# One core: table pairs in one load, the first tile's search in halves, new orders, 16 row groups added by VectorE and 4 by TensorE

## The diff under test

The row groups that TensorE adds up are the four of tile 0 alone; VectorE adds up the 16 of tiles 4 to 7, and `add_mlp(4)` opens its accumulator instead of closing one. The down and up rows of a table pair come in one load of 512 KB (4 KB per partition) into a ring of five slots, of which two lie where the gate and up weights were and can be filled before the one-hot matmuls end; silu's output ring goes from two slots to three. The key search of tile 0 runs two heads at a time, with the row indices of each half handed on by themselves. The attention weights come in two loads, keys and values are separate steps, the position bias is loaded ahead of them, and the mask is waited for only by the scores. The orders of all five engines are new. Parts of the diff are left out, among them the rest of the written-out orders.

```diff
 GATHERED = len(GATHER)
 GROUPS = GATHERED * HEADS
 
-BY_PE = 2 * HEADS
+BY_PE = HEADS
+BY_DVE = GATHER[BY_PE // HEADS:]
 STEPS = 2 * DENSE
 
 WSCALE = float(2 ** 14)
 STEP = 16
-RING = 4
+RING = 5
+SILU_RING = 3
 ROW_RING = 3
 
 
 FINISH = [0, 4, 5, 6, 7, 3, 1, 2]
 
 CHOOSE = [0, 1, 4, 2, 3, 5, 6, 7]
+
+PARTS = 2
 
...
+        (gatewT, upwT), (pairs_low,) = shared(
             [("gatewT", [P, DK, INTER], F32), ("upwT", [P, DK, INTER], F32)],
-            [("dT", [P, RING, 2, DK, P], F32)])
-
-        (up_rows, silu_S), (onehot_y, weighted_x, onehot_x) = shared(
-            [("up_rows", [P, RING, 2, D], F32), ("silu_S", [P, 2, WIDTH], F32)],
+            [("pairs_low", [P, 2, 2, 2, D], F32)])
+        (pairs_high, silu_S), (onehot_y, weighted_x, onehot_x) = shared(
+            [("pairs_high", [P, RING - 2, 2, 2, D], F32), ("silu_S", [P, SILU_RING, WIDTH], F32)],
             [("onehot_y", [P, 2, KEYS, STEP], F16), ("weighted_x", [P, 2, 4, 32, STEP], F16),
              ("onehot_x", [P, 2, 32, STEP], F16)])
+
+        def pair(p):
+
+            slot = p % RING
+            return pairs_low[:, slot] if slot < 2 else pairs_high[:, slot - 2]
 
         row_sum = sb("row_sum", [P, 2, D], F32)
         querywT = sb("querywT", [P, DK, D], F32)
...
                 sp.dma_start(tokwT[:, k, :], tok_wT[k]).then_inc(in_w[k], 16)
                 sp.dma_start(xT[:, 0, k, :], x_t[0, :, k, :]).then_inc(in_x[0][k], 16)
-            sp.dma_start(posb[:, :, :], pos_bias).then_inc(in_const, 16)
-            sp.dma_start(attnwT[:, :, :], attn_wT).then_inc(in_attnw, 16)
+                if k == 3:
+                    sp.dma_start(posb[:, :, :], pos_bias).then_inc(in_posb, 16)
+            for i in range(2):
+                sp.dma_start(attnwT[:, i, :, :], attn_wT[i]).then_inc(in_attnw[i], 16)
             sp.dma_start(consts[:, :], constants).then_inc(in_const, 16)
...
-            def load_down(p):
+            def load_pair(p):
                 if p == 0:
                     sp.wait_ge(up_done, 2 * MK)
-                elif p >= RING:
-                    sp.wait_ge(dots_done, 2 * (p - RING) + 2)
-                sp.dma_start(dT[:, p % RING, :, :, :], down_pairs[p]).then_inc(in_dT[p % RING], 16)
...
-                if p == 0:
+                elif p == 2:
                     sp.wait_ge(region_done, 2 * STEPS)
                 elif p >= RING:
                     sp.wait_ge(table_added, 2 * (p - RING) + 2)
-                sp.dma_start(up_rows[:, p % RING, :, :], up_pairs[p]).then_inc(in_up[p % RING], 16)
...
+                sp.dma_start(pair(p), table_pairs[p]).then_inc(in_pair[p % RING], 16)
+
+            load_pair(0)
+            load_pair(1)
+            load_pair(2)
+            load_pair(3)
...
-                    if h == 0 and j == 0:
-                        pool.wait_ge(index_ready, g + 1)
+                    if j == 0 and g == 0 and h % (HEADS // PARTS) == 0:
+                        pool.wait_ge(index_ready, h // (HEADS // PARTS) + 1)
+                    elif j == 0 and g > 0 and h == 0:
+                        pool.wait_ge(index_ready, PARTS + g)
                     if ROW_RING <= n < BY_PE + ROW_RING:
                         pool.wait_ge(diag_used, TOPK * (n - ROW_RING) + j + 1)
...
             gathers(76, 80)
             gathers(80, 84)
+            final_rstd(0)
             gathers(84, 88)
             gathers(88, 92)
+            final_rstd(1)
             gathers(92, 96)
...
-            final_rstd(0)
-            final_rstd(1)
-            final_rstd(2)
...
             def chunk_dots(c):
-                r, i = c // 2 % RING, c % 2
-                pe.wait_ge(in_dT[r], 16 * (c // (2 * RING) + 1))
+                p, i = divmod(c, 2)
+                pe.wait_ge(in_pair[p % RING], 16 * (p // RING + 1))
...
-                if t == GATHER[2]:
+                if t == 4 and t in BY_DVE:
+                    pe.wait_ge(h1T_ready, TILES)
+                elif t == 5:
                     pe.wait_ge(gates_ready, 4 * STEPS)
-                elif t in GATHER[3:]:
-                    pe.wait_ge(added, TOPK * HEADS * (GATHER.index(t) - 3) + 2)
+                elif t in (6, 7):
+                    pe.wait_ge(added, TOPK * HEADS * BY_DVE.index(t - 1) + 2)
                 elif t == FIRST:
                     pe.wait_ge(gates_ready, 4 * STEPS)
                 elif t == LAST - 1:
                     pe.wait_ge(var2_ready, 1)
-                opens = t in GATHER[2:] + [FIRST, LAST - 1]
+                opens = t in BY_DVE + [FIRST, LAST - 1]
                 for q in range(MK):
                     last = pe.matmul(acc(t), mT[:, q, t * P:(t + 1) * P], downwT[:, q, :], start=(opens and q == 0),
...
             similarities(3)
-            attend(6)
+            add_rows(0)
+            add_rows(1)
             turn_probs(7)
-            add_rows(1)
+            turn_h1(6)
...
+            query(6)
+            add_rows(2)
+            add_rows(3)
             hidden_up(1)
+            turn_h1(7)
             hidden_gate(2)
             hidden_up(2)
             hidden_gate(3)
-            add_rows(2)
-            turn_h1(7)
-            similarities(5)
-            add_rows(3)
             hidden_up(3)
             hidden_gate(4)
             hidden_up(4)
             hidden_gate(5)
-            query(6)
             hidden_up(5)
             hidden_gate(6)
             hidden_up(6)
             hidden_gate(7)
             hidden_up(7)
-            add_rows(4)
-            add_mlp(0)
-            add_rows(5)
-            add_rows(6)
-            similarities(6)
...
+            add_mlp(4)
             build(0)
             build(1)
-            add_rows(7)
+            add_mlp(0)
             build(2)
             build(3)
             build(4)
             build(5)
-            add_mlp(4)
+            similarities(6)
+            chunk_dots(0)
+            query(7)
+            add_mlp(1)
             add_mlp(5)
-            add_mlp(1)
-            query(7)
-            chunk_dots(0)
             chunk_dots(1)
+            chunk_dots(2)
+            chunk_dots(3)
+            add_mlp(6)
             add_mlp(2)
             add_mlp(3)
-            similarities(7)
-            chunk_dots(2)
-            chunk_dots(3)
+            chunk_dots(4)
             add_table(0)
             add_table(1)
-            chunk_dots(4)
             chunk_dots(5)
             chunk_dots(6)
             chunk_dots(7)
@@ -703,44 +705,44 @@
             add_table(2)
             add_table(3)
             add_table(4)
+            similarities(7)
             add_table(5)
...
             add_table(6)
             chunk_dots(11)
             chunk_dots(12)
-            chunk_dots(13)
-            chunk_dots(14)
             add_table(7)
             add_table(8)
-            chunk_dots(15)
...
                 act.wait_ge(dots_done, c + 1)
-                if c >= 2:
-                    act.wait_ge(gated, c - 1)
-                act.activation(silu_S[:, c % 2, :], dots_bank[c % 2][:, 0:WIDTH], ACT.Silu).then_inc(silu_S_ready, 1)
+                if c >= SILU_RING:
+                    act.wait_ge(gated, c - SILU_RING + 1)
+                act.activation(silu_S[:, c % SILU_RING, :], dots_bank[c % 2][:, 0:WIDTH], ACT.Silu).then_inc(silu_S_ready, 1)
 
             keys_out(0)
+            keys_out(1)
...
+                n = HEADS // PARTS if t == CHOOSE[0] else HEADS
+                return range(n * part, n * (part + 1))
+
+            def top_keys(t, part):
                 dve.wait_ge(sims_ready, 2 * CHOOSE.index(t) + 2)
-                for s, h in pairs:
-                    last = dve.max(top_val[:, s, h, :], sim(t, s, h))
+                for h in heads_of(t, part):
+                    for s in range(2):
+                        last = dve.max(top_val[:, s, h, :], sim(t, s, h))
                 step(last)
 
-            def key_indices(t):
-                for s, h in pairs:
-                    last = dve.max_index(top_idx[:, s, h, :], top_val[:, s, h, :], sim(t, s, h))
-                last.then_inc(sims_read, 1)
-
-            def top_pairs(t):
+            def key_indices(t, part):
+                for h in heads_of(t, part):
+                    for s in range(2):
...
+                a, b, n = heads[0], heads[-1] + 1, len(heads)
                 sums = pair_sum[:, :, :, :].rearrange("p h i j -> p h (i j)")
                 step(dve.tensor_tensor(
-                    pair_sum[:, :, :, :], top_val[:, 0].unsqueeze(3).broadcast_to([P, HEADS, TOPK, TOPK]),
-                    top_val[:, 1].unsqueeze(2).broadcast_to([P, HEADS, TOPK, TOPK]), ALU.add))
-                for h in range(HEADS):
+                    pair_sum[:, a:b, :, :], top_val[:, 0, a:b, :].unsqueeze(3).broadcast_to([P, n, TOPK, TOPK]),
...
                 sums = pair_sum[:, :, :, :].rearrange("p h i j -> p h (i j)")
-                for h in range(HEADS):
+                for h in heads:
```

(192 more changed lines are left out.)

422 lines of the change are left out of this document (204 added, 218 removed).

## The program it belongs to

```python
# 16 patches of 16x16x3 per image -> tokens of 256
h  = patches(x) @ W.T + b + pos_emb
# causal attention within one image's 16 tokens; the tokens themselves are the queries
K, V = split(h @ Wa.T)
a  = softmax(h @ K.T + causal) @ V
h1 = layernorm(h + (h + a))
# expert rows: 4 heads, 8 picks of each, out of 4096 rows
q      = (h1 @ w_queries.T).reshape(b, t, 2, 4, 32)
sim    = einsum('btphn,hkpn->pbthk', q, keys)           # 128 keys each way
sx, ix = top_k(sim[0], 8); sy, iy = top_k(sim[1], 8)
scores, pos = top_k(all pair sums of sx and sy, 8)
indices = take(ix * 128 + iy, pos)                      # clipped to the 4096 rows
ew  = silu(h1 . down_embed[indices]) * softmax(scores)
moe = sum over picks of ew * up_embed[indices]
mlp = (silu(h1 @ w_gate.T) * (h1 @ w_up.T)) @ w_down.T
out = layernorm(h1 + mlp + moe)
```

## Baseline

| | before |
|---|---|
| time, median of 3 | 314.27 us (310.08 to 315.43) |
| the profiled execution's own time | 310.41 us |
| its span | 308.5 us |
| TensorE (PE) busy | 263.3 us, 85% of the span |
| VectorE (DVE) busy | 236.1 us, 77% |
| ScalarE (ACT) busy | 99.9 us, 32% |
| GpSimd (POOL) busy | 181.1 us, 59% |
| DMA: gathers / loads and stores | 59.3% / 16.4% of 16 engines' span |
| granted TensorE clock, mean | 0.907 of full speed |

### Its profile

The page is one execution under the profiler, slowest core; times in us unless marked ns, Lnnn a source line. Parts: engine busy times, 40 slices in busy tenths (PEclk is TensorE's granted clock), DMA queues, the critical chain, the costliest instruction groups (busy, mean ns, idle before and its releaser), DMA issues.

```text
span 308.5 us, 4510 instructions
## 1 busy us (share of the span) xinstructions
PE 263.3 (85%) x1384; PEld 200.5 (65%) x1384; DVE 236.1 (77%) x995; ACT 99.9 (32%) x238; POOL 181.1 (59%) x183
## 2 busy tenths in 40 slices
PE   5699997896999999999999999793679999475950
PEld 4599885775764845789799875482357876143840
DVE  0113899877878999899789699935799988646993
ACT  1033332166443624765566121322010152120000
POOL 3000127877677676578888578766478777773011
PEclk9999997999599999996675899998599999977995
DMA  6990006899989889586655999999979899988502
GB/s 192 331 387 3 1 4 185 169 180 188 197 187 191 184 195 195 147 184 175 166 164 167 291 295 184 233 184 260 227 206 270 260 272 275 211 198 210 171 0 68
DMA packets 24375, 58.70 MB, mean 190 GB/s; under 512 B 3745, under 2 KB 10529, under 8 KB 24353
## 3 DMA queue, kind: packets, MB, share of 16 engines
q0 software_dynamic: 12800, 41.95, 59.3%
q1 hardware_dynamic: 11552, 16.47, 16.4%
HBM read 57.36 MB, written 1.05 MB: 189 GB/s over the span
## 4 chain that ended last, share of the span: by engine, by line
PE 56%; DMA 22%; DVE 9%; POOL 5%; issue 3%; SPq 2%; ACT 1%; DVEq 0%
DMA dT<-in_down_pairs 14%; PE keys_bank L500 9%; PE keys_bank L493 7%; DMA rows<-in_table,row_index 6%; PE last_bank L568 6%; PE y_bank L523 5%; POOL rows L323 5%; PE keys_bank L557 4%; PE side_bank L523 4%; PE mixed_bank L557 4%; PE side_bank L568 3%; PE sims L481 2%; DVE rows L1088 2%; PE mixed_bank L408 2%; DMA consts<-in_constants 2%
## 5 line engine op out<-in xcount | busy, mean ns | idle before, releaser
L323 POOL DMA_INDIRECT rows<-in_table,row_index x160 | 168.1, 1051 | 66.3 <-issue 37.8
L1088 DVE CUSTOM_DVE_ANT_0 rows<-rows,h 128x256 f32<-128x256 f32 x160 | 56.9, 420 | 21.5 <-DMA rows<-in_table,row_index 21.4
L493 PE MATMUL keys_bank<-h1T,dT 128*128 128x384 f32 x128 | 49.5, 533 | 21.5 <-DMA dT<-in_down_pairs 18.1
L493 PEld LDWEIGHTS keys_bank<-h1T,dT 128*128 128x128 f32 x128 | 25.6, 205 | 41.1 <-DMA dT<-in_down_pairs 21.6
L1109 DVE SCALAR_TENSOR_TENSOR row_sum<-rows,weight,row_sum 128x256 f32<-128x256 f32 x90 | 36.7, 479 | 0.2
L568 PE MATMUL last_bank<-up_rows,S 128*128 128x256 f32 x128 | 33.7, 387 | 0.0
L833 ACT ACTIVATE silu_S<-keys_bank 128x384 f32<-128x384 f32 x32 | 15.4, 489 | 56.2 <-PE keys_bank L493 46.1
L810 ACT ACTIVATE diag<-consts,weight 128x128 f32<-128x128 f32 x64 | 23.6, 401 | 13.7 <-PE side_bank L523 7.6
L568 PEld LDWEIGHTS last_bank<-up_rows,S 128*128 128x128 f32 x128 | 24.9, 194 | 3.6
L330 POOL TENSOR_TENSOR small<-small,minus_half 128x1 f32<-128x1 f32 x8 | 4.7, 581 | 34.7 <-DVE small L1003 34.6
L1144 DVE TENSOR_TENSOR S<-silu_S,S 128x384 f32<-128x384 f32 x32 | 16.9, 554 | 6.7 <-ACT silu_S L833 6.4
(11 more groups left out here) (117 smaller groups left out, 454.6 us busy)
## 6 DMA issues: line engine op xcount, KB each, us to landing
dT<-in_down_pairs SPq DMA_DIRECT2D x16, 256.0 KB, 8.1
up_rows<-in_up_embed SPq DMA_DIRECT2D x16, 256.0 KB, 7.2
rows<-in_table,row_index POOLq DMA_INDIRECT x160, 5.7
xT<-in_x_t SPq DMA_DIRECT2D x6, 384.0 KB, 7.1
out_h<-h SPq DMA_DIRECT2D x8, 128.0 KB, 2.2
tokwT<-in_tok_wT SPq DMA_DIRECT2D x6, 128.0 KB, 2.7
xT<-in_x_t SPq DMA_DIRECT2D x6, 128.0 KB, 2.8
attnwT<-in_attn_wT SPq DMA_DIRECT2D x1, 512.0 KB, 5.1
```

The lines of the kernel that those rows point to most:

```text
L323: pool.indirect_dma_start(out=rows[:, n % ROW_RING, j, :], out_offset=None, in_=table, in_offset=bass.IndirectOffsetOnAxis(ap=row_index[:, ...
L493: last = pe.matmul(dots_bank[c % 2][:, 0:WIDTH], dT[:, r, i, k, :], h1T[:, k, FIRST * P:LAST * P], start=(k == 0), stop=(k == DK - 1))
L1088: last = dve.tensor_tensor_reduce(rows[:, n % ROW_RING, j, 0:D], rows[:, n % ROW_RING, j, 0:D], h1[:, t, :], 1.0, 0.0, ALU.mult, ALU.add, ...
```

## Measured

Run time went up by 5.0%.

| | before | changed |
|---|---|---|
| time, median | 314.53 us (10 runs) | 327.68 us (10 runs) |
| range of the runs | 310.08 to 317.42 | 326.19 to 329.36 |
| ratio, 95% interval | | 1.0495 (1.0438 to 1.0552) |
| span of the profiled execution | 308.5 us | 324.0 us |
| VectorE / TensorE busy | 236.1 / 263.3 us | 248.8 / 253.9 us |

The change made the kernel 5% slower. The ratio and its interval rest on the fast runs alone; the medians and ranges in the table are of all runs, and by the medians alone it would be 4%.

A forecast was written before the change was run, and what follows sets the result against it. Bound by TensorE in the middle and GpSimd's gathers: 7.6 us from DMA share, 3 from an earlier first gather, 4 from table pairs, less about 1, make 13 to 14 us off 310.4 profiled and 314.27 median, near 299 us, range 287 to 311.

The forecast's parts named there:

- What bounds the kernel: Where the change acts: TensorE through most of the middle of the span, and GpSimd's row gathers, issued from 44.21 to 278.54 us.
- TensorE freed of tile 4's adds lets the DMA share in 120 to 160 us rise from 0.71 to 0.90, 7.6 us: Middle of the span: 17.0 us of y_bank matmuls leave TensorE, so gathers and loads get 7.6 us ahead.
- The first gather 8 to 10 us earlier, of which 3 count: Start of the gathers: halves, split attention weights and lighter constant wait bring the first forward; ring of 24 rows limits gain.
- Table pairs remove most waits for loads, 4 us: Chunk matmuls: five slots of table pairs remove most of 18.1 us of waits for dT; 4 us counted, DMA nearly full.
- VectorE's longer queue gives back about 1 us: VectorE: 32 more adds, 13 to 15 us, raise its busy time from 236.1 to about 251 us; about 1 us lost.
- The way in which the prediction saw the time end at 321 us: 120 to 160 us: VectorE runs late, holding gather buffers and table gates; some 7 us above before; chance of slower 0.05.

## Afterwards

### Why the prediction was wrong

**The main cause.** The kernel's end follows the stream of GpSimd's gathers, and a gather needs a buffer that an add has freed. The change made the freeing adds later, by giving tile 4's to VectorE and by the new orders; either alone costs as much as both. In the changed kernel the gather that needs tile 4's first buffer starts at 139.3 us, having waited 17.0 us for an add of VectorE; in the kernel before it starts at 126.2, having waited 4.25 for one of TensorE. The 97th gather starts at 205.4 us for 186.4, the last at 300.4 for 278.5, and the span ends at 324.0 for 308.5. From the 97th gather to the end all ten kernels traced took 117 to 125 us, with the DMA engines 0.95 busy in the kernel before and 0.97 in the changed one up to the last gather, so the loss lies ahead of it. Of the 19.0 us lost there 15.5 were left at the end: the stretch to the last gather took 2.8 us more, and the tail behind it 6.3 us less (23.7 us for 30.0). With the freeing adds of VectorE moved forward, its sum for tile 4 started without the MLP product, and the amount of its work the same (249 us), the ratio to the kernel before fell from 1.050 to 1.025 (1.016 to 1.033). The 97th gather there still starts at 200.0 us: between the 57th and the 97th it lost 10.5 us more than the kernel before in waits over 1 us for a buffer, and 4.9 us in longer issues of the gathers themselves. Why those issues are longer was not tested.

**What bounds the kernel: right as to the gathers.** The prediction named the gathers, and TensorE in the middle of the span. Over the ten kernels the start of the 97th gather ran from 186.4 to 215.1 us, and the earliest had the shortest span (308.5 us), the latest the longest (335.9 us).

**"TensorE freed of tile 4's adds lets the DMA share in 120 to 160 us rise from 0.71 to 0.90, 7.6 us": wrong, and this is the step that failed.** The share fell to 0.45. The prediction counted the adds as work taken off a busy engine, and let VectorE's turn to free the same buffers cost about 1 us. VectorE's sum for a tile starts from the tile's MLP product, so its first add waits for that product, for all eight gate and up steps, and for its own place in VectorE's queue. TensorE's adds need no MLP product; they stood only behind the last gate and up matmul, and began as it ended (125.3 us). The kernel before with this move alone took 335.8 us, ratio 1.053 (1.040 to 1.067), and the gather waited 20.6 us: the last product of the stage stood at 138.75 us in VectorE's queue and the first add at 143.2. With VectorE's sum started without the MLP product and the adds early, that wait shrank to 3.9 us, but the ratio stayed at 1.042 (1.027 to 1.057): the adds then stood ahead of VectorE's part in the one-hot matmuls, which ended at 185 us in place of 169, and tile 5's first add waits for those.

**The new orders were not priced: the second failure.** With tile 4 given back to TensorE and its surroundings put in the sequence of before, the kernel still had a ratio of 1.052 (1.041 to 1.064). The gate and up matmuls ended at 136.9 us in it, and at 135.1 us in the changed kernel, for 125.5 before, so that adds behind them are 10 us late whoever makes them. From 86 to 116 us TensorE was busy for 22.7 of 30 us in the changed kernel, where it had been busy for all 30. The longest of the waits was for VectorE's product of a gate and up step (start us, us, ..., idle ahead and its releaser):

```profile
114.24 3.09 PE L497 MATMUL keys_bank<-h1T,upwT 128*128 128x512 f32 x4 [3.50 <-DVE mT L1140]
```

In VectorE's new order the first add of tile 5 also stands behind the dots of a group whose rows have not landed, and behind the search of tile 6. The changed kernel's VectorE timeline shows it (dots of that group up to 187 us, search, then the adds):

```profile
187.07 0.41 DVE L1172 TENSOR_TENSOR h<-row_sum 128x256 f32<-128x256 f32 x1
...
188.27 0.16 DVE L1116 TENSOR_TENSOR weight<-silu_dots,soft 128x8 f32<-128x8 f32 x1
188.34 1.64 DVE L1023 MAX8 top_val<-simS 128x8 f32<-128x128 f32 x8
...
192.12 0.46 DVE L1130 SCALAR_TENSOR_TENSOR row_sum<-rows,weight,h 128x256 f32<-128x256 f32 x1
```

VectorE had waited for those rows until 184.3 us, from 175.6 on. In the kernel before the same add starts at 174.6 us. Put ahead of both in the kernel with tile 4 on TensorE, with its MLP product and silu, it brought the ratio from 1.052 to 1.036 (1.026 to 1.046); the two intervals overlap, so that gain is likely and not certain. The move and the orders are not two halves of the loss: each alone costs about what both cost together, and each delays the same gather, the 57th, to 144.0 us (the move alone), 137.7 (the orders alone) and 139.3 (both).

**"The first gather 8 to 10 us earlier, of which 3 count": the first half right, the gain zero.** It came 11.3 us earlier. After 24 gathers the ring was full and the stream waited 9.6 us for TensorE's first add. The 25th gather in GpSimd's timeline, before and changed:

```profile
76.90 0.96 POOL L323 DMA_INDIRECT rows<-in_table,row_index  x1 [0.30 <-issue]
```

```profile
79.56 0.94 POOL L314 DMA_INDIRECT rows<-in_table,row_index  x1 [9.60 <-PE side_bank L520]
```

The prediction took the row at 81.98 us for the first adds of before, but that is the second group; the first is added at 69.4 us, as TensorE's timeline of the kernel before shows:

```profile
69.38 3.72 PE L523 MATMUL side_bank<-rows,diag 128*128 128x256 f32 x16 [0.25 <-ACT diag L810]
```

In the changed order it is added at 78.6 us, so the 25th gather starts at 79.6 us where it started at 76.9. The lead was lost, and 2.7 us more.

**"Table pairs remove most waits for loads, 4 us": the waits went, the gain is not shown.** TensorE's wait for table loads ahead of the chunk matmuls fell from 18.1 to 3.4 us. Its wait for silu rose from 3.3 to 13.9 us, and from the 97th gather to the end it took 118.6 us against 122.1, inside the spread of all kernels. The tail behind the last gather did get shorter, 22.9 to 24.4 us in the seven kernels with pairs and new late orders, against 29.5 to 30.0 in the three without. No run took the pairs alone, so what they gave of that is open.

**"VectorE's longer queue gives back about 1 us": mis-sized.** The adds themselves were priced nearly rightly (12.2 us more, for 13 to 15). Their cost is in what stands behind them: the whole move cost 4 to 5%, some 13 to 17 us. The way in which the prediction saw the time end at 321 us, VectorE holding the gather buffers, is what the trace shows at the 57th gather, and the time was 327.7 us. But VectorE's load is not needed for it: with TensorE adding tile 4 in the new orders the 57th gather waited 15.1 us all the same.

### What to carry to other kernels

Where a ring of buffers feeds the stream that sets the end, price a moved operation by when it frees its buffer, and not by its busy time: list what it waits for in its new place (here an MLP product and the queue of an engine busy for 36.4 of 40 us), and compare that moment with the one of before. A head start is worth no more than the ring's depth; look for what frees its first slot. When stalls move as you remove them, find one event late in the chain (here the 97th gather) from which all variants take about the same time, and judge every edit by it.

### What the runs showed of the hardware

A gather's issue on GpSimd took 0.95 to 0.98 us at the median of each kernel, but some took 3.9 to 6.1 us, and the longest lay over VectorE's f16 one-hot steps. In the changed kernel, GpSimd and then VectorE:

```profile
150.06 3.89 POOL L314 DMA_INDIRECT rows<-in_table,row_index  x1 [0.30 <-DVE row_sum L1130]
```

```profile
150.43 0.42 DVE L1150 TENSOR_TENSOR onehot_x<-grid,selT 128x512 f16<-128x512 f16 x1
150.77 1.22 DVE L1153 TENSOR_TENSOR onehot_y<-grid,selT 128x2048 f16<-128x2048 f16 x1
151.90 1.22 DVE L1156 TENSOR_TENSOR weighted_x<-onehot_x,selW 128x2048 f16<-128x2048 f16 x1
```

The longest, 6.1 us, lay over two such blocks in a row (180.0 to 186.1 us, the kernel before with the move alone). The issues of the 160 gathers took 168.1 us before and 179.2 in the changed kernel. The Trainium skill, "SBUF — State Buffer", section "Who interferes with whom", says that VectorE instructions with two SBUF inputs contend with GpSimd's reads, and that tensor_tensor was not seen to hold up the making of descriptors; these traces show long gathers beside just such instructions. They do not show that such a step always makes a gather long: in the kernel before, the 12 gathers that overlap one took 0.95 to 2.59 us. Nor are all long ones beside such steps: one of 3.34 us at 257.57 us lay beside f32 adds and gates, and the 146th gather took 3.8 us in all seven kernels with the new late orders, beside f32 adds and gates too. The few beside one-hot steps do not make up the 11 us either, as the other gathers also took longer, 1.08 us in the mean for 1.01. That one causes the other was not tested.

The second thing: all ten kernels, with TensorE's mean granted clock between 0.85 and 0.91 of full speed, took the same 117 to 125 us from the 97th gather to the end. In the kernel before and in the changed one the DMA engines were 0.95 and 0.97 busy there up to the last gather, moving 232 and 235 GB/s. Ahead of it (126 to 186 us and 139 to 205 us) their share was 0.75 and 0.64, and what was lost there did not come back in the gathers behind it.
